# A graph and attention layer on one core: maximum products moved behind the up products, two down products behind the projection, even segment steps, five gather pairs

**Profiler page.** How to read it: one execution, slowest core, us unless ns; L and a number is a source line. 1 busy time by engine, 2 the same in 40 slices (tenths; PEclk the granted TensorE clock), 3 DMA queues, 4 the chain that set the end, 5 groups by cost and what they waited for, 6 DMA issues and landing times.

```text
span 4052.3 us, 79927 instructions
## 1 busy us (share of the span) xinstructions
PE 3530.4 (87%) x20598; PEld 1761.5 (43%) x20598; DVE 2452.8 (61%) x5425; ACT 1240.9 (31%) x2222; POOL 2231.6 (55%) x2217
## 2 busy tenths in 40 slices
PE   6299999999999998788888888888988888898899
PEld 2144455544555545344334434443443344344455
DVE  5755555455554544566666666666666666765676
ACT  0233343333333332222212122221212221222676
POOL 1217777777777777556556565565656565552000
PEclk9699999999999997899999999999999999999999
DMA  2211112111111111456556656665666565664353
GB/s 81 78 60 51 52 44 65 45 54 55 44 55 55 54 34 44 156 181 197 185 173 210 184 182 187 199 187 173 207 186 184 181 214 178 186 188 151 128 206 138
DMA packets 244412, 529.89 MB, mean 131 GB/s; under 512 B 78420, under 2 KB 78548, under 8 KB 239512
## 3 DMA queue, kind: packets, MB, share of 16 engines
q0 software_dynamic: 124928, 303.70, 26.0%
q1 hardware_dynamic: 110616, 205.18, 14.3%
q10 hardware_dynamic: 8448, 16.78, 1.2%
HBM read 420.83 MB, written 104.66 MB: 130 GB/s over the span
## 4 chain that ended last, share of the span: by engine, by line
PE 67%; DVE 15%; issue 11%; ACT 3%; DVEq 2%; DMA 2%; SPq 0%; POOL 0%; ACTq 0%; POOLq 0%
PE ps L1420 22%; PE ps L1602 9%; PE ps L1611 7%; PE ps L1514 6%; PE ps L1675 5%; PE ps L1738 3%; PE ps L1661 3%; PE ps L1800 3%; DVE nmax L1250 2%; PE ps L1490 1%; DVE slots L1049 1%; DVE nmax L1106 1%; PE ps L1503 1%; PE ps L1666 1%; DVE arena L1164 1%
## 5 line engine op out<-in xcount | busy, mean ns | idle before, releaser
L643 POOL DMA_INDIRECT arena<-h_d,slots x1152 | 1184.2, 1028 | 860.2 <-PE ps L1602 578.6
L635 POOL DMA_INDIRECT slots_d<-edge x1024 | 1006.5, 983 | 481.5 <-issue 334.3
L1175 DVE SCALAR_TENSOR_TENSOR arena<-arena,keep,ps 128x512 f32<-128x512 f32 x576 | 428.7, 744 | 322.0 <-PE ps L1602 249.5
L1602 PE MATMUL ps<-arena 128*64 128x512 f16 x3456 | 492.7, 404 | 44.0 <-DVE arena L1164 40.1
L1611 PE MATMUL ps<-w_s,arena 128*128 128x512 f16 x1536 | 384.9, 407 | 112.8 <-DVE nmax L1250 108.4
L1420 PE MATMUL ps<-arena 128*128 128x512 f16 x1536 | 364.5, 392 | 30.8 <-ACT arena L724 29.3
L1420 PE MATMUL ps<-arena,w_s 128*128 128x512 f16 x1536 | 356.3, 384 | 26.6 <-DVE arena L1311 26.6
L1164 DVE SCALAR_TENSOR_TENSOR arena<-lane_ids,slots 128x128 f16<-128x128 f32 x1156 | 351.7, 346 | 0.2 <-DVE slots L1323 0.2
L1611 PEld LDWEIGHTS ps<-w_s,arena 128*128 128x128 f16 x1536 | 149.8, 103 | 336.8 <-DVE nmax L1250 124.3
L1602 PEld LDWEIGHTS ps<-arena 128*64 128x64 f16 x3456 | 161.0, 113 | 287.4 <-issue 113.3
L1514 PE MATMUL ps<-arena 128*128 128x65 f32 x2048 | 263.1, 291 | 11.7 <-DVE kv L1069 11.7
(11 more groups left out here) (228 smaller groups left out, 4508.6 us busy)
## 6 DMA issues: line engine op xcount, KB each, us to landing
arena<-h_d,slots POOLq DMA_INDIRECT x1152
arena<-qT_d SPq DMA_DIRECT2D x17, 1024.0 KB
arena<-xn_d SPq DMA_DIRECT2D x17, 1024.0 KB, 6.2
agg_d<-arena SPq DMA_DIRECT2D x129, 128.0 KB
arena<-in_x SPq DMA_DIRECT2D x16, 1024.0 KB
xn_d<-arena SPq DMA_DIRECT2D x16, 1024.0 KB, 4.5
qT_d<-arena SPq DMA_DIRECT2D x16, 1024.0 KB
h_d<-arena SPq DMA_DIRECT2D x16, 1024.0 KB, 4.4
```

Source lines behind the costliest of these rows:

```text
L635: pool.indirect_dma_start(out=slots_d, out_offset=bass.IndirectOffsetOnAxis(ap=addr[:, c:c + 1], axis=0), in_=rec[:, c, :], in_offset=None ...
L643: pool.indirect_dma_start(out=ring[:, gr % GS, t, :], out_offset=None, in_=h_d, in_offset=bass.IndirectOffsetOnAxis(ap=slots[:, gr * GT + ...
L1175: vec.scalar_tensor_tensor(acc[:, k % AR, :], acc[:, (k - 1) % AR, :], keep[:, bass.ds(s, 1)], ps[:, SEG0 + k % 2, :], ALU.mult, ALU.add). ...
L1602: ins = mm(ps[u * LANES:(u + 1) * LANES, SEG0 + k % 2, :], oh[:, k % 2 * SUP + u, p, :], ring[:, gr % GS, k % GSUP * SUP + u, q * D:(q + 1 ...
```

**Starting point.**

| | before |
|---|---|
| median of three runs | 4041.64 us (4038.75 to 4041.88) |
| profiled execution, its own time | 4054.4 us |
| its span in the profile | 4052.3 us |
| TensorE (PE) busy in the span | 3530.4 us, 87% |
| VectorE (DVE) busy | 2452.8 us, 61% |
| ScalarE (ACT) busy | 1240.9 us, 31% |
| GpSimd (POOL) busy | 2231.6 us, 55% |
| mean granted TensorE clock | 0.938 of full speed |
| between 1900 and 3500 us: PE, DVE, ACT, POOL busy | 1393.4, 1054.4, 353.2, 939.9 us |
| between 1900 and 3500 us: granted clock, DMA share | 0.94, 0.62 |

**Task.**

```python
def reference(x, src, dst, edge_weight, ...):          # x: 8192 x 512, 131072 edges
    xn = layernorm(x)
    x = x + gnn(xn, ...) + mix(xn, ...)
    return x + ffn(layernorm(x), ...)                   # two lower-triangular 512 x 512 products, gelu between

def gnn(x, weight, row, col, vals):
    h = x @ weight.T
    return segment_sum(vals[:, None] * h[col], row, 8192)

def mix(x, ...):                                        # 8 heads of 64, 256 features, HID = 1024
    q, k, v = split((layernorm(x) * g1 + be1) @ Wqkv + bqkv)
    fq, fk = (exp(t @ P - max(t @ P)) / 16 for t in (q, k))
    attn = (fq @ (fk.T @ v)) / (fq @ (sum(fk) + 1e-6))
    x = x + attn @ Wproj + bproj
    h2 = layernorm(x) * g2 + be2
    return x + gelu(h2 @ W1 + b1) @ W2 + b2
```

**Modification.**

- The sixteen maximum products of the next chunk follow the up products of this one (two or three each, `NEXT_MAX`); those of chunk 0 are done ahead of it.
- Down products 0 and 1 of the chunk before stand between the features, 2 and 3 behind the projection.
- The segment steps stand at new places, in ones and twos.
- `AR` goes from 8 to 4 and `GS` from 4 to 5 pairs; the two last rows of y have their own buffer `y23`.
- ScalarE makes two of the four rows of z2. W1 is scaled by g2 and b1 gets be2 @ W1 in the setup, and the low part of h2T is now taken from the transposition's bank.

```diff
-GS = 4
-AR = 8
+GS = 5
+AR = 4
+NEXT_MAX = (2, 2, 2, 2, 2, 3, 3, 0)
+NEXT_ROW = {2: 0, 4: 1, 6: 2, 7: 3}
...
+    mm = feature(0, 1) + down(0) + feature(2, 3) + down(1) + feature(4) + [("a", 0)] + feature(5)
+    mm += feature(6) + [("a", 1)] + feature(7) + [("a", 2), ("a", 3)] + some("proj") + down(2) + down(3)
+    for j in range(JB):
+        mm.append(("up", j))
+        if not last:
+            mm += [("e", m) for m in next_max(j)]
...
-SEG_AT = ("d0 m0 d1 m1 d2 m2 m3 x f1 f3 n0 f4 f5 n1 f6 f7 n2 n3 p y h0 h1 h2 h3 u0 u1 u2 u3 u4 u5 u6 u7").split()
-SEG_FULL = (2, 1, 2, 1, 2, 1, 2, 1, 1, 1, 1, 1, 1, 1, 1, 1, 2, 2, 2, 2) + (1,) * (KB + JB)
+SEG_AT = ("f1 d0 m0 f3 n0 d1 m1 f4 f5 n1 f6 f7 n2 n3 p0 p1 p2 p3 d2 d3 y h0 h1 h2 h3 u0 u1 u2 u3 u4 u5 u6 u7").split()
+SEG_FULL = (1, 1, 1, 1, 2, 1, 1, 1, 1, 2, 1, 1, 2, 2) + (1,) * 7 + (0, 1, 1, 1) + (1, 2) * (JB // 2)
...
+            act.wait_ge(pe_bias, 2)
+            for k in range(KB):
+                part = raw[:, k * HID:(k + 1) * HID]
+                a.activation(part, part, ACT.Copy, scale=g2w[:, k:k + 1]).then_inc(scaled, 1)
...
+                hold(act, rows_made, i + 1)
+                for t in range(2, NT):
+                    a.activation(z2[:, t, :], x1[:, t, :], ACT.Identity, bias=shift[:, t:t + 1], scale=rstd[:, t:t + 1])\
+                        .then_inc(z2_made, 1)
...
-                    both(s, h2T[:, 0, k, :], ps[:, TR0 + k % 2, :], ACT.Identity, bias=be2c[:, k:k + 1], scale=g2c[:, k:k + 1])
+                    a.activation(h2T[:, 0, k, :], ps[:, TR0 + k % 2, :], ACT.Copy).then_inc(hi_made, 1)
...
                 norm_rows(i)
-                if not first:
-                    take_down(i - 1, NT - 1)
+                down_step(2)
+                down_step(3)
                 fill("y")
...
-                        vec.tensor_tensor(to[:, 1, k, :], tmp_b[:, (u0 + k) % MMB, :], to[:, 0, k, :], ALU.subtract)\
-                            .then_inc(lo_made, 1)
+                        of = tmp_b[:, k % MMB, :] if part == "up" else ps[:, TR0 + k % 2, :]
+                        vec.tensor_tensor(to[:, 1, k, :], of, to[:, 0, k, :], ALU.subtract).then_inc(lo_made, 1)
+                        if part == "up" and not ends:
+                            for m in next_max(k):
+                                maximum_b(i + 1, m, mm_b(i, ("e", m)), bank_b(i, ("e", m)))
...
             low(flat(f1_s[:, 1]), flat(f1_raw), flat(f1_s[:, 0]), ffn_low)
+            add_b2(last)
...
+            for j in range(JB):
+                for k in range(KB):
+                    ins = mm(ps[:, 4, 16 + j:17 + j], raw[:, k * HID + j * P:k * HID + (j + 1) * P], be2c[:, k:k + 1],
+                             start=k == 0, stop=k == KB - 1)
+            ins.then_inc(pe_bias, 1)
...
                 for k in range(KB):
                     if k >= 2:
-                        pe.wait_ge(hi_made, b_val(i, ("h", k - 2)))
+                        pe.wait_ge(lo_made, b_val(i, ("h", k - 2)))
                     transposes(ps[:, TR0 + k % 2, :], z2, k)
...
+                    if not last:
+                        if j == 0:
+                            pe.wait_ge(qb_loaded, i * 16 + 32)
+                        for m in next_max(j):
+                            max_product(m, take(("e", m))[0])
+                        if j in NEXT_ROW:
+                            max_turn(i + 1, NEXT_ROW[j])
                     fill(f"u{j}")
```

More of the change, by code:

```diff
@@ L97, with next_max, b_orders @@
 FU = MS
[L100 to L106, removed]
-    feature = lambda *units: [("f", 2 * u + e) for u in units for e in range(2)]
-    mm += feature(0, 1, 2, 3, 4) + [("a", 0)] + feature(5, 6) + [("a", 1)] + feature(7) + [("a", 2), ("a", 3)] + some("proj")
-    if not first:
[L110 to L115, removed]
+NEXT_MAX = (2, 2, 2, 2, 2, 3, 3, 0)
+NEXT_ROW = {2: 0, 4: 1, 6: 2, 7: 3}
+def next_max(j):
+    return range(sum(NEXT_MAX[:j]), sum(NEXT_MAX[:j + 1]))
+def b_orders(first=False, last=False):
+    feature = lambda *units: [("f", 2 * u + e) for u in units for e in range(2)]
+    down = lambda t: [] if first else [("down", t)]
+    mm = feature(0, 1) + down(0) + feature(2, 3) + down(1) + feature(4) + [("a", 0)] + feature(5)
[4 more added lines that the diff above has]
+            mm += [("e", m) for m in next_max(j)]
+    return order_of(mm)
+MM_B1 = b_orders(first=True)
+MM_B = b_orders()
+MM_BL = b_orders(last=True)
 HL_BT = order_of(some("att") + some("h") + some("up", JB))
 HL_B = len(HL_BT)
-MM_B0 = CHUNKS * len(MM_A)
+MM_B0 = CHUNKS * len(MM_A) + MS
 MM_BB = MM_B0 + len(MM_B1) - len(MM_B)
-MM_D0 = MM_BB + CHUNKS * len(MM_B)
-for o in (MM_A, MM_B, MM_B1):
+MM_D0 = MM_BB + (CHUNKS - 1) * len(MM_B) + len(MM_BL)
+for o in (MM_A, MM_B, MM_B1, MM_BL):
     assert not len(o) % MMB
-SEG_AT = ("d0 m0 d1 m1 d2 m2 m3 x f1 f3 n0 f4 f5 n1 f6 f7 n2 n3 p y h0 h1 h2 h3 u0 u1 u2 u3 u4 u5 u6 u7").split()
-SEG_FULL = (2, 1, 2, 1, 2, 1, 2, 1, 1, 1, 1, 1, 1, 1, 1, 1, 2, 2, 2, 2) + (1,) * (KB + JB)
-SEG_LESS = (0, 1, 0, 1, 0, 1, 1, 0, 1, 1, 1, 1, 1, 1, 1, 1, 2, 2, 0, 0) + (0,) * (KB + JB)
+SEG_AT = ("f1 d0 m0 f3 n0 d1 m1 f4 f5 n1 f6 f7 n2 n3 p0 p1 p2 p3 d2 d3 y h0 h1 h2 h3 u0 u1 u2 u3 u4 u5 u6 u7").split()
+SEG_FULL = (1, 1, 1, 1, 2, 1, 1, 1, 1, 2, 1, 1, 2, 2) + (1,) * 7 + (0, 1, 1, 1) + (1, 2) * (JB // 2)
+SEG_LESS = (1,) * 16 + (0,) * (5 + KB + JB)
 def seg_plan(count):
@@ L284, in build @@
         tmp_c = lay(KB, CT)
-        at[0] += (AR - KB) * D + D
+        at[0] += (AR - KB) * D + 2 * D
         z3T = lay(2, KB, CT, dt=F16); fT = lay(2, KB, CT, dt=F16)
@@ L342, in mm_b, with b_table @@
         def mm_b(i, key):
-            first = isinstance(i, int) and i == 0
-            return MM_B0 + MM_B1[key] + 1 if first else i * len(MM_B) + (MM_BB + MM_B[key] + 1)
+            if isinstance(i, int) and i == 0:
+                return MM_B0 + MM_B1[key] + 1
+            return i * len(MM_B) + (MM_BB + b_table(i)[key] + 1)
+        def b_table(i):
+            if isinstance(i, int):
+                return MM_B1 if i == 0 else MM_BL if i == CHUNKS - 1 else MM_B
+            return MM_B
         def mm_down(i, t):
@@ L349, in mm_down @@
                 return MM_D0 + t + 1
-            return (i + 1) * len(MM_B) + (MM_BB + MM_B["down", t] + 1)
+            return mm_b(i + 1, ("down", t))
         def bank_b(i, key):
-            first = isinstance(i, int) and i == 0
-            return mm_bank((MM_B1 if first else MM_B)[key])
+            return mm_bank(b_table(i)[key])
         class Chain:
@@ L508, in b_chunk @@
             def b_chunk(i, count):
-                f1, f2, f3 = (seg_before(count, p) // AR * AR for p in ("m2", "f7", "p"))
+                f1, f2, f3, f4 = (seg_before(count, p) // AR * AR for p in ("m1", "f7", "d2", "y"))
                 flush(i, 0, f1)
@@ L516, in b_chunk @@
                 load_xn(i)
+                flush(i, f3, f4)
                 store_y3(i - 1)
-                flush(i, f3, count)
+                flush(i, f4, count)
             with sp.Fori(B1, CHUNKS - 1) as i:
@@ L758, in att_high, with max_row, b_chunk @@
                 a.activation(attT[:, 0, h, :], bank_b(i, ("a", h)), ACT.Copy).then_inc(hi_made, 1)
-            def b_chunk(i):
-                first = isinstance(i, int) and i == 0
[L762 to L767, removed]
+            def max_row(i, t):
+                act.wait_ge(mt_full, i * NT + (t + 1))
+                a.activation(maxT[:, t * P:(t + 1) * P], ps[:, TR0 + t % 2, t * P:(t + 1) * P], ACT.Copy)\
+                    .then_inc(mt_made, 1)
+            def b_chunk(i, last=False):
+                first = isinstance(i, int) and i == 0
                 for u in range(FU):
+                    if u == 4 and not first:
+                        hold(act, lo_made, b_val(i - 1, ("up", JB - 1)))
                     feature_exp(i, u)
@@ L773, in b_chunk @@
                 att_high(i, 3)
[L775 to L782, removed]
+                hold(act, rows_made, i + 1)
+                for t in range(2, NT):
+                    a.activation(z2[:, t, :], x1[:, t, :], ACT.Identity, bias=shift[:, t:t + 1], scale=rstd[:, t:t + 1])\
+                        .then_inc(z2_made, 1)
                 for k in range(KB):
-                    s = slot(k)
                     act.wait_ge(tr_full, i * KB + (k + 1))
-                    both(s, h2T[:, 0, k, :], ps[:, TR0 + k % 2, :], ACT.Identity, bias=be2c[:, k:k + 1], scale=g2c[:, k:k + 1])
+                    a.activation(h2T[:, 0, k, :], ps[:, TR0 + k % 2, :], ACT.Copy).then_inc(hi_made, 1)
                 act.dma_start(z2, x_v[:, i, :, :]).then_inc(xres_loaded, 16)
                 for j in range(JB):
-                    s = slot(KB + j)
+                    if j >= MMB:
+                        hold(act, lo_made, b_val(i, ("up", j - MMB)))
                     act.wait_ge(mm_full, mm_b(i, ("up", j)))
-                    both(s, gT[:, 0, j, :], bank_b(i, ("up", j)), ACT.Gelu, bias=b1c[:, j:j + 1], scale=1.0 / WS)
```

(146 more changed lines are left out.)

19 lines of the change are left out of this document (10 added, 9 removed).

**Estimate beforehand.** TensorE was taken to set the second phase's time. A net gain of about 13 us a chunk, 190 to 195 us in all, against some 10 us of setup and 2 us of tail, gave about 3855 us; predicted 3850, range 3790 to 3940.

**Effect.** Run time went down by 1.0%.

The changed kernel took 4005.38 us (median of four runs, 3985.7 to 4012.4) against 4041.76 us for the kernel before beside it: a ratio of 0.9898, 95% interval 0.9869 to 0.9927. It is faster by about 1%, where 3850 us, almost 5%, had been forecast.

The account below looks back on a forecast made before the run.

Parts of the forecast that it names:

- the waits for maxima and for z2 go away: Second phase, TensorE: waits for row maxima and normalised rows z2, 147.5 us in 1600 us, 12.9 us a chunk, would be won.
- 2.5 us a chunk would be given back: Chunk loop: estimated new losses, 2 us at transpositions waiting for VectorE's low part and perhaps 0.5 us in the up stage.
- 2 us for the transpositions: Chunk loop: a transposition now waits for VectorE's low part of an earlier one, estimated to cost 2 us a chunk.
- 0.5 us for the up stage: Up stage: VectorE is nearly as loaded as TensorE there, so perhaps 0.5 us a chunk is lost.
- the clock would win back 2.5 us a chunk: Down product after the 4.7 us stop: its first half took 5.30 us, the second 2.76 us; about 2.5 us a chunk regained.
- the holds by SyncE would stay small, since the steps are evenly placed: Accumulator slots: at most two steps now follow in one place, which was held to speak against long holds by SyncE.
- the way to a slower time that was named: Four slots: block stores hold VectorE's sums and TensorE, some 500 us, half hidden, giving about 4100 us; slower had chance 0.05.
- The setup: Before the chunk loop: scaling W1 by g2 and folding be2 into b1 would add some 10 us.

**Why the prediction was wrong.**

The change took 4005.4 us against 4041.8 us, and 3850 us was forecast. The main cause is that TensorE got two new stops in each chunk, 2.0 to 3.8 us and 1.7 to 3.2 us long, and that the fp32 attention product behind either of them ran at the lower clock in seven of twelve chunks. One stop comes from VectorE adding b2 ahead of the first down product, the other from SyncE, which stands at the store of y and so doesn't release accumulator slots. With the additions of b2 left out the kernel took 3926.5 us, with the store of y issued later 3924.2 us, and with both 3877.4 us: 128 us of the 155 us that were missing. The two are told apart by the runs with one of them gone: without the additions the first attention product was at full speed in every chunk and the second slow in ten of twelve; with the later store the second was at full speed in every chunk and the first slow in nine of twelve. Leaving the additions out also spares VectorE 2.45 us a chunk, so these times are the price of the additions there, and no run shows what they cost at another place.

In a chunk, TensorE was idle 4.8 us less than before (13.3 us for 18.1 us), but busy 1.9 us more with the same matrix work (124.2 us for 122.4 us). With both stops taken away it was busy 118.0 us and idle 10.0 us (from 1393.4, 1444.9 and 1475.5 us of busy time between 1900 and 3500 us, at 140.5, 137.6 and 128.0 us a chunk). So about 6.2 of the 9.6 us a chunk between these two runs are the clock, and 3.4 us the waiting.

- **That the waits for maxima and for z2 go away was right.** In 1600 us they fell from 147.5 to 11.9 us; the 135.6 us between them are 11.9 us for each of 11.4 chunks, where 12.9 us had been counted.
- **That 2.5 us a chunk would be given back was the term that failed.** It counted 2 us for the transpositions and 0.5 us for the up stage; the first measured 7.3 us in 1600 us, 0.6 us a chunk, and the wait of the up stage was 16.6 us, no more than the 18.7 us before. It left out what the moved parts meet at their new place. The first down product now stands at the head of the chunk, behind the turn of VectorE's loop (3.27 us idle in the chunk shown) and behind two additions of 1.2 us each, and the bank that it fills is needed by the fourth feature pair: 35.5 us. The steps' wait for one-hot tiles rose from 32.6 to 73.2 us, and the wait of down products for VectorE's sums of the projection from 2.8 to 13.9 us. These three make 87 us more in 1600 us, 7.5 us a chunk.
- **That the clock would win back 2.5 us a chunk came out with the wrong sign.** The cost of a stop was read rightly: before, the granted clock was 0.50 over the 5.30 us of the down half behind the 4.7 us stop. With that stop gone the down half takes 2.76 us, but the slow stretch moved to the attention products: 4.77 us each where they had been 3.76 us, four a chunk, a loss of 4 us. After a stop of 2.01 us the granted clock was 0.53 for 11 us, and one product took 7.09 us in place of 3.79 us. With both new stops away the win was there: 118.0 us of busy time a chunk against 122.4 us before.
- **That the holds by SyncE would stay small, since the steps are evenly placed, was wrong; and the way to a slower time that was named, four slots whose block stores hold VectorE, was only a part of them.** VectorE's waits for SyncE went from 45.4 to 209.9 us in 1600 us. With four gather pairs the changed kernel took 4012.7 us with four slots and 3979.0 us with eight, and the kernel before was 3% slower with four slots. But the segment step behind the second down product waited 4.4 us for SyncE with four slots as with eight, and 4.8 us without any block store; it waited 0.4 us once the store of y came later. What held it was SyncE's order of work, in which that store waits for the second down product's addition before later slots are released.
- **The setup was mis-sized.** 10 us had been counted for scaling W1 and folding be2 into b1. Phase A's first transposition began at 220.39 us and had begun at 198.43 us: 22 us, of which 18 us are left at the first projection. The 64 small products that fold be2 into b1 (13.79 us) waited for a late VectorE sum, and ScalarE waited for them, as the changed kernel's timelines show, of TensorE and then of ScalarE:

```profile
160.45 13.79 PE L1506 MATMUL ps<-be2c,arena 128*128 128x1 f32 x64 [10.91 <-DVE bk L981]
220.39 1.97 PE L1525 MATMUL ps<-ident,arena 128*128 128x128 f32 x8 [46.16 <-ACT arena L711]
```

```profile
174.33 4.26 ACT L695 ACTIVATE arena<-arena,g2w 128x1024 f32<-128x1024 f32 x4 [62.15 <-PE ps L1506]
```

Before, ScalarE had begun that work at 147.90 us. The sum over the spans closes: 17.9 us later at the first chunk's projection, 55.8 us won from there to the last chunk's, 3.8 us won behind it, 41.6 us in all before rounding.

What is left of the missing time, 27 us of 155, fits the setup's extra 8 to 12 us and the holds by SyncE that remain with four slots; no run took these away together with the other two, so it is not shown.

**What to carry to other kernels.**

A product that is moved to fill a wait brings its reader along: look at what the reading engine does at the new place, and which bank hangs on it, before the old wait is counted as won. An engine that both releases buffers and issues other transfers in order passes each of its waits on to whoever needs the buffers; put a store where its data have long been ready. Price a stop of TensorE by what runs behind it, too: where the clock fell after one of 2 us, it cost another 3.3 us on the next fp32 product alone.

**What was not expected of the hardware.**

- A stop of about 2 us was enough, in the chunk shown, for 11 us at the lower clock (0.53); between 2516 and 2526 us, with TensorE busy throughout, it was 1.00. The length of the stop alone does not decide it: a stop of 2.01 us was followed by a product of 7.09 us and one of 3.12 us, in another chunk, by one of 3.79 us. What decides it is open here.
- VectorE was idle 3.27 us at the turn of the chunk loop, for nothing that the profile names; in the changed kernel and five of its variants the first step of a chunk waited 3.4 to 3.7 us on average, and part of that is put down to other engines. The Trainium skill, page "Runtime: NRT & Kernel Launch", section "Instruction fetch mechanics", says that a taken branch out of the prefetched code forces a fetch before execution goes on. The 3.27 us agree with that; no run took the turn away, so the cause is argued and not shown.
- Four slots for eight cost 3% in the old order and about 1% in the new one, with the same work. In the new order eight slots also put the store of y ahead of all releases of a chunk, so the two differences are not of the slots alone.
